# Expert block: top-four routing by eight-largest and position instructions, products of gate and up on DVE, weight transposes among the items

**Trace summary.** How to read it: one execution, slowest core, us unless ns; L and a number is a source line. 1 busy time by engine, 2 the same in 40 slices (tenths; PEclk the granted TensorE clock), 3 DMA queues, 4 the chain that set the end, 5 groups by cost and what they waited for, 6 DMA issues and landing times. The chain is left out here.

```text
span 856.7 us, 10825 instructions; the slowest of 8 cores (850.5 to 856.7 us)
## 1 busy us (share of the span) xinstructions
PE 645.0 (75%) x3625; PEld 386.3 (45%) x3625; DVE 534.9 (62%) x1432; ACT 365.4 (43%) x598; POOL 222.9 (26%) x280
## 2 busy tenths in 40 slices
PE   0999668999999996997996856795785515734985
PEld 0786454445445544775883431221352303521543
DVE  4466973777877764443876767652767668255613
ACT  1454445666666652332554410475432242210561
POOL 0200412444444432545642700000342204000000
PEclk9999877999999997998997876898687556667997
DMA  9100000000000000002000001000000000001000
GB/s 259 52 0 1 0 26 1 2 2 1 1 2 2 1 2 1 1 1 94 5 1 0 1 10 52 15 2 1 0 1 0 0 0 1 0 24 52 2 2 13
DMA packets 6527, 13.45 MB, mean 16 GB/s; under 512 B 1768, under 2 KB 5064, under 8 KB 6088
## 3 DMA queue, kind: packets, MB, share of 16 engines
q1 hardware_dynamic: 6040, 9.77, 3.5%
q10 hardware_dynamic: 432, 2.99, 1.3%
HBM read 9.25 MB, written 0.26 MB: 11 GB/s over the span
## 5 line engine op out<-in xcount | busy, mean ns | idle before, releaser
L1519 ACT ACTIVATE a_Pb<-PS 128x1024 f32<-128x1024 f32 (+3 forms) x64 | 53.7, 865 | 85.1 <-PE PS L1429 42.8
L1574 DVE TENSOR_REDUCE a_mx<-PS 128x1 f32<-128x512 f32 (+3 forms) x128 | 67.3, 581 | 34.7 <-PE PS L1412 21.1
L1410 PE MATMUL PS<-Ks,Qs 128*128 128x512 bf16 (+3 forms) x128 | 46.1, 402 | 21.1 <-issue 15.7
L476 ACT ACTIVATE r_gates<-PS,W 128x256 f32<-128x256 f32 x96 | 41.0, 474 | 47.1 <-PE PS L433 45.0
L1835 PE MATMUL PS<-XT,W 128*128 128x512 f32 (+1 forms) x112 | 60.8, 655 | 0.0
L2168 DVE TENSOR_TENSOR XN<-XN,PS 128x1024 f32<-128x1024 f32 x32 | 38.7, 1211 | 20.9 <-ACT ms_xt L1980 18.3
L427 PE MATMUL PS<-XT,W 128*128 128x256 f32 x192 | 50.0, 399 | 0.8 <-DMA own_slot<-own 0.8
L1427 PE MATMUL PS<-Qs,Ks 128*128 128x512 bf16 (+3 forms) x128 | 36.3, 359 | 16.2 <-issue 14.4
L433 PE MATMUL PS<-r_c,W 128*128 128x256 f32 x192 | 48.5, 390 | 0.0
L1987 ACT ACTIVATE XN<-PS 128x1024 f32<-128x1024 f32 x32 | 32.9, 1029 | 24.5 <-PE PS L1867 24.4
L1375 POOL CAST a_ms<-a_mx 128x16 bf16<-128x16 f32 x8 | 1.6, 196 | 154.4 <-DVE a_mx L1574 154.4
(11 more groups left out here) (398 smaller groups left out, 1634.5 us busy)
## 6 DMA issues: line engine op xcount, KB each, us to landing
W<-w ACTq DMA_DIRECT2D x1, 1900.0 KB, 18.1
W<-w SPq DMA_DIRECT2D x1, 1900.0 KB, 21.7
WE<-e SPq DMA_DIRECT2D x1, 1536.0 KB, 11.0
Qs<-a_qparts SPq DMA_DIRECT2D x48, 32.0 KB
Ks<-a_kparts SPq DMA_DIRECT2D x48, 32.0 KB
X<-x SPq DMA_DIRECT2D x2, 512.0 KB, 8.6
X<-x ACTq DMA_DIRECT2D x2, 512.0 KB, 9.3
r_w_raw<-q SPq DMA_DIRECT2D x1, 560.0 KB, 7.0
```

Of the source, the lines that this page charges most:

```text
L476: act.activation(gates[:, h_, k, :], banks[3 * h_ + k][:, 0:HALF], fn, bias=w(b)).then_inc(gate_ready, 1)
L1410: mm = pe.matmul(bank[:, 0:cols], Qs[:, h, qt * P:(qt + 1) * P], Ks[:, h, 0:cols], start=True, stop=not causal)
L1519: act.activation(Pb[:, kt % 2, 2 * pair:2 * pair + 2, q0:N], PS[:, 2 * pair:2 * pair + 2, q0:N], ACT.Exp).then_inc(exped, 1)
L1574: take(s, kind, n, lambda bank: dve.tensor_reduce(mx[:, s % 2, qt * JH + j:qt * JH + j + 1], bank[:, 0:cols], AX_X, ALU.max))
```

**Starting point.**

- median of 3 runs: 857.32 us (857.03 to 859.1)
- profiled execution, its own time: 858.53 us
- span of its slowest core: 856.7 us (cores 850.5 to 856.7)
- busy PE / DVE / ACT / POOL: 645.0 / 534.9 / 365.4 / 222.9 us
- first expert block, logits to last statistics: about 461 to 500 us
- second expert block: about 607 to 647 us
- granted clock, 467 to 485 us and 485 to 501 us: 0.97 and 0.79

**Computes.**

```python
# E = 16 experts, I = 64, 4 groups of 4, best 2 groups, best 4 experts
scores = jax.nn.sigmoid(xf @ gate_w.T)
sfc = scores + gate_bias
g_scores = jax.lax.top_k(sfc.reshape(n, NG, epg), 2)[0].sum(-1)
_, gidx = jax.lax.top_k(g_scores, TG)
...
_, topk_idx = jax.lax.top_k(masked, K)
topk_w = jnp.take_along_axis(scores, topk_idx, axis=1)
topk_w = topk_w / (topk_w.sum(-1, keepdims=True) + 1e-20) * 2.5
cw = (jax.nn.one_hot(topk_idx, E) * topk_w[..., None]).sum(1)
act = jax.nn.silu(hg) * hu            # all experts, all tokens
y = jnp.einsum('nei,ne,ehi->nh', act, cw, Wd)
shared = jax.nn.silu(xf @ Ws_g.T) * (xf @ Ws_u.T) @ Ws_d.T
```

**Modification.** Three parts. The four rounds of "find the largest, mark its first place, mask it" become one `max` (eight largest) and one `max_index` (their positions) for each of the four tokens, and a comparison with the numbers of the experts: 33 steps instead of 55. The product of SiLU and up is made by DVE, which reads up from PSUM; ScalarE's copy and POOL's multiplication go. DVE issues eight routing steps, and then five after each product; the weight transposes stand after item 7 instead of after item 8.

```diff
-        work, cand, hot, picked, cw = (sb(x, tk) for x in ("work", "cand", "hot", "picked", "cw"))
+        work, hot, picked, cw = (sb(x, tk) for x in ("work", "hot", "picked", "cw"))
+        best8, index8 = sb("best8", [P, TPG, 8]), sb("index8", [P, TPG, 8], U32)
+        first4, chosen = sb("first4", [P, TPG, TOPK]), sb("chosen", [P, TPG, TOPK, E])
         hi, lo = sb("hi", [P, TPG * NGRP, 2]), sb("lo", [P, TPG * NGRP, 2])
         g1, g2, gs, grank, gsel, gpen = (sb(x, [P, TPG * NGRP]) for x in ("g1", "g2", "gs", "grank", "gsel", "gpen"))
         beat, tie = sb("beat", [P, TPG, NGRP * NGRP]), sb("tie", [P, TPG, NGRP * NGRP])
-        best, first, total, rtotal = (sb(x, [P, TPG]) for x in ("best", "first", "total", "rtotal"))
+        total, rtotal = (sb(x, [P, TPG]) for x in ("total", "rtotal"))
...
-        sil, ups, hid = sb("sil", [P, 2, N]), sb("ups", [P, 2, N]), sb("hid", [P, 2, N])
+        sil, hid = sb("sil", [P, 2, N]), sb("hid", [P, 2, N])
...
                 if i >= 2:
-                    pe.wait_ge(up_copied, i - 1)
+
+                    pe.wait_ge(prod, i - 1)
                 pe.matmul(up_bank(i), weights(i, False), XT[:, :], start=True, stop=True).then_inc(gate_up, 1)
                 if i == 3:
 
                     pe.wait_ge(prod, 1)
                     to_tokens(pe, out_bank, product[:, 0, :], w("Wsd"), True, False)
-
-            pe.wait_ge(const, 3)
-            pe.wait_ge(r, ROUTE_STEPS)
-            for t in range(TPG):
-                mm = pe.transpose(select_bank(0)[0:96, :].bitcast(BF16)[:, t * P:(t + 1) * P], cws[:, t, :], idb[:, :])
-            mm.then_inc(wturned, 1)
+                if i == TURNED_AFTER:
+
+                    pe.wait_ge(const, 3)
+                    pe.wait_ge(r, ROUTE_STEPS)
+                    for t in range(TPG):
+                        mm = pe.transpose(select_bank(0)[0:96, :].bitcast(BF16)[:, t * P:(t + 1) * P], cws[:, t, :], idb[:, :])
+                    mm.then_inc(wturned, 1)
             pe.wait_ge(wcopied, 1)
...
                 act.activation(sil[:, i % 2, :], gate_bank(i), ACT.Silu).then_inc(silu_ready, 1)
-                act.wait_ge(gate_up, 2 * i + 2)
-                act.activation(ups[:, i % 2, :], up_bank(i), ACT.Copy).then_inc(up_copied, 1)
-            act.wait_ge(wturned, 1)
-            act.activation(cwT[0:96, :], select_bank(0)[0:96, :].bitcast(BF16)[:, 0:N], ACT.Copy).then_inc(wcopied, 1)
+                if i == TURNED_AFTER:
+                    act.wait_ge(wturned, 1)
+                    act.activation(cwT[0:96, :], select_bank(0)[0:96, :].bitcast(BF16)[:, 0:N], ACT.Copy).then_inc(wcopied, 1)
             prefetch_table(act, env, ACT.Sqrt)
...
-            for i in range(ITEMS):
-                pool.wait_ge(silu_ready, i + 1)
-                pool.wait_ge(up_copied, i + 1)
-                if i >= 1:
-
-                    pool.wait_ge(prod, i)
-                pool.tensor_tensor(product[:, i, :], sil[:, i % 2, :], ups[:, i % 2, :], ALU.mult).then_inc(prod, 1)
...
-            for k in range(TOPK):
-                step(dve.tensor_reduce(best[:, :], work[:, :, :], AX_X, ALU.max))
-                step(dve.tensor_tensor(cand[:, :, :], work[:, :, :], pert(best), ALU.is_equal))
-                step(dve.tensor_tensor(cand[:, :, :], cand[:, :, :], w("prio").unsqueeze(1).to_broadcast([P, TPG, E]), ALU.mult))
-                step(dve.tensor_reduce(first[:, :], cand[:, :, :], AX_X, ALU.max))
-                step(dve.tensor_tensor(hot[:, :, :], cand[:, :, :], pert(first), ALU.is_equal))
-
-                step(dve.tensor_copy(picked[:, :, :], hot[:, :, :]) if k == 0 else
-                           dve.tensor_tensor(picked[:, :, :], picked[:, :, :], hot[:, :, :], ALU.add))
-                if k < TOPK - 1:
-                    step(dve.scalar_tensor_tensor(work[:, :, :], hot[:, :, :], BIG, work[:, :, :], ALU.mult, ALU.add))
...
                 count[0] += 1
                 ins.then_inc(r, 1)
-                dve.wait_ge(r, count[0])
...
+                at = count[0]
+                yield
+                dve.wait_ge(r, at)
+
+            def route():
+                sc = scores[:, :, :]
+                dve.wait_ge(scored, 1)
+                yield from step(dve.tensor_tensor(work[:, :, :], sc, w("gateb").unsqueeze(1).to_broadcast([P, TPG, E]), ALU.add))
...
+                for t in range(TPG):
+                    top = dve.max(best8[:, t, :], work[:, t, :])
+                yield from step(top)
+                for t in range(TPG):
+                    at = dve.max_index(index8[:, t, :], best8[:, t, :], work[:, t, :])
+                yield from step(at)
+
+                place = first4[:, :, :].rearrange("p t k -> p (t k)").unsqueeze(2).to_broadcast([P, TPG * TOPK, E])
+                which = w("prio").unsqueeze(1).to_broadcast([P, TPG * TOPK, E])
+                yield from step(dve.tensor_scalar(first4[:, :, :], index8[:, :, 0:TOPK], -1.0, float(E), ALU.mult, ALU.add))
+                yield from step(dve.tensor_tensor(chosen[:, :, :, :].rearrange("p t k e -> p (t k) e"), which, place, ALU.is_equal))
+                yield from step(dve.tensor_reduce(picked[:, :, :], chosen[:, :, :, :].rearrange("p t k e -> p t e k"), AX_X, ALU.add))
+
...
+            def product_of(i):
+
+                dve.wait_ge(silu_ready, i + 1)
+                dve.wait_ge(gate_up, 2 * i + 2)
+                dve.tensor_tensor(product[:, i, :], sil[:, i % 2, :], up_bank(i), ALU.mult).then_inc(prod, 1)
+
+            routing = route()
+            for _ in range(ROUTE_FIRST):
+                next(routing)
+            for i in range(ITEMS):
+                product_of(i)
+                for _ in range(ROUTE_BETWEEN):
+                    next(routing, None)
+            in_turn(routing)
             assert count[0] == ROUTE_STEPS, count[0]
 
             dve.scalar_tensor_tensor(X[:, :, :], XN[:, :, :], 0.5, X[:, :, :], ALU.mult, ALU.add).then_inc(own, 1)
...
-ROUTE_STEPS = 1 + 7 + 9 + 7 * TOPK - 1 + 6 + 5
+ROUTE_FIRST, ROUTE_BETWEEN, TURNED_AFTER = 8, 5, 7
+ROUTE_STEPS = 1 + 7 + 9 + 5 + 6 + 5
```

More of the change, by code:

```diff
@@ L801, in mixture_of_experts @@
         gate_up = sem("gate_up")
-        silu_ready, up_copied = sem("silu"), sem("up_copied")
+        silu_ready = sem("silu")
         prod = sem("prod")
@@ L957, in _ @@
[L957 to L968, removed]
+                at = count[0]
[5 more added lines that the diff above has]
+                yield from step(dve.tensor_tensor(work[:, :, :], sc, w("gateb").unsqueeze(1).to_broadcast([P, TPG, E]), ALU.add))
+                pairs = work[:, :, :].rearrange("p t (g a b) -> p (t g) a b", g=NGRP, a=2)
+                a, b = pairs[:, :, :, 0:1].rearrange("p s a o -> p s (a o)"), pairs[:, :, :, 1:2].rearrange("p s a o -> p s (a o)")
+                yield from step(dve.tensor_tensor(hi[:, :, :], a, b, ALU.max))
+                yield from step(dve.tensor_tensor(lo[:, :, :], a, b, ALU.min))
+                col = lambda t, k: t[:, :, k:k + 1].rearrange("p s o -> p (s o)")
+                yield from step(dve.tensor_tensor(g1[:, :], col(hi, 0), col(hi, 1), ALU.max))
+                yield from step(dve.tensor_tensor(g2[:, :], col(hi, 0), col(hi, 1), ALU.min))
+                yield from step(dve.tensor_tensor(gs[:, :], col(lo, 0), col(lo, 1), ALU.max))
+                yield from step(dve.tensor_tensor(gsel[:, :], g2[:, :], gs[:, :], ALU.max))
+                yield from step(dve.tensor_tensor(gs[:, :], g1[:, :], gsel[:, :], ALU.add))
+                gv = gs[:, :].rearrange("p (t g) -> p t g", t=TPG)
+                mine = gv.unsqueeze(3).to_broadcast([P, TPG, NGRP, NGRP])
+                other = gv.unsqueeze(2).to_broadcast([P, TPG, NGRP, NGRP])
+                four = lambda t: t[:, :, :].rearrange("p t (a b) -> p t a b", a=NGRP)
+                yield from step(dve.tensor_tensor(four(beat), other, mine, ALU.is_gt))
+                yield from step(dve.tensor_tensor(four(tie), other, mine, ALU.is_equal))
+                yield from step(dve.tensor_tensor(tie[:, :, :], tie[:, :, :], w("lower4").unsqueeze(1).to_broadcast([P, TPG, NGRP * NGRP]), ALU.mult))
+                yield from step(dve.tensor_tensor(beat[:, :, :], beat[:, :, :], tie[:, :, :], ALU.add))
+                yield from step(dve.tensor_reduce(grank[:, :], four(beat).rearrange("p t a b -> p (t a) b"), AX_X, ALU.add))
+                yield from step(dve.tensor_scalar(gsel[:, :], grank[:, :], TOPG - 0.5, None, ALU.is_lt))
+                yield from step(dve.tensor_scalar(gpen[:, :], gsel[:, :], -1.0, -BIG, ALU.add, ALU.mult))
+                perg = lambda t: t[:, :].unsqueeze(2).to_broadcast([P, TPG * NGRP, EPG])
+                wv = work[:, :, :].rearrange("p t (g e) -> p (t g) e", g=NGRP)
+                yield from step(dve.tensor_tensor(wv, wv, perg(gsel), ALU.mult))
+                yield from step(dve.tensor_tensor(wv, wv, perg(gpen), ALU.add))
+                dve.wait_ge(zeroed, 1)
```

(14 more changed lines are left out.)

**Predicted.** DVE's routing chain, not PE, was taken to bound the end of gate and up; 5 us from earlier hidden products and 4.4 us from the clock sum to 9.4, some 8.8 likeliest, giving 848.5 us, range 846 to 853.

**Effect.** New time over old: 0.9916, so faster.

The kernel took 851.47 us (median of 5 runs, 848.47 to 852.26) against 857.32 us (856.89 to 859.1). The ratio is 0.9916, with a 95% interval of 0.9894 to 0.9938: 0.8% faster. Ratios here compare undisturbed runs alone, while medians are over all runs.

What follows compares the result with a forecast made beforehand.

Steps and rivals of the forecast that it cites:

- That routing, not PE, set the end of the stretch: Expert blocks, end of gate and up: PE sits idle 2.7 us because DVE's routing chain is still running.
- That DVE can carry nine products beside the routing: Expert blocks: DVE needs 2.0 us per item against PE's 1.72, yet routing ends near 477.5, before the transposes.
- the guess of 0.1 to 0.2 us each: Routing on DVE: assumed time of each eight-largest and position instruction, for which the profile had no row.
- A first hidden product 2.5 us earlier per block: End of gate and up: first hidden product starts at 483.75, 2.5 us earlier per block, 5 us for two.
- push the last up matmul back by 0.4 us: Transposes moved before item 8 add 0.4 us on PE, so up of item 8 ends at 482.3.
- Product and scaling: DVE after the last up matmul: product ends at 483.0, then residual scaling of 0.69 us, ending at 483.75.
- The clock's part, 2.2 us per block: Down stage: with a shorter PE gap the clock mostly holds, 9.7 instead of 11.9 us; 4.4 us in all.
- the sum: Both expert blocks: 5 us from earlier hidden products plus 4.4 us from the clock, 9.4 us; 8.8 taken as likeliest.

**Why the prediction was right on the gain, and where it was off.**

The forecast was 848.5 us, between 846 and 853; the measured 851.47 us lies 3 us above its likeliest value. That it is no further off is in part luck: the blocks gave more than forecast, and unchanged code behind them took more than that back.

**Main cause.** The routing chain of DVE ended 2.7 us after PE's last gate or up matmul and held up the whole down stage; cutting it from 55 to 33 steps takes it off the path: it now ends 2.9 us before PE comes to the transposes. Put into the old kernel alone, with products and transposes where they were, the short routing gave a ratio of 0.9921 (851.71 us), against 0.9916 (851.47 us) for the whole change. The long routing with the products on DVE gave 0.9995.

**That routing, not PE, set the end of the stretch** was right: the weight transposes, which had 2.71 us of idle time ahead of them, have none.

**That DVE can carry nine products beside the routing** was right: the routing was forecast to end 14.8 us after the first gate matmul and ended at 13.9, with four eight-largest instructions in 0.41 us and position pairs every 0.15 us, inside the guess of 0.1 to 0.2 us each. But no part of the gain is shown to come from the move. The kernel before paid for POOL's products in stretched steps, 7.6 us a block, and DVE now pays 6.2 us for them. With the short routing both are off the path: it ended at 12.0 us with the products on POOL and at 13.9 with them on DVE, and PE reached its last item later than either. The whole change with only the transposes put back last gave a ratio of 0.9885 (0.9854 to 0.9916), the short routing alone 0.9921 (0.9894 to 0.9948); the intervals overlap, so a gain of a microsecond or two by the products is neither shown nor excluded.

**A first hidden product 2.5 us earlier per block** was too little: it came 3.2 us earlier in the first block (23.54 to 20.35 us after the first gate matmul, the slowest cores compared) and 2.95 us in the second (24.04 to 21.09). The transposes did not push the last up matmul back by 0.4 us: the clock rose a little earlier in that run and a transpose group took only 0.2 us of PE's pace. Product and scaling followed each other every 0.60 us, not 0.69.

**The clock's part, 2.2 us per block,** was right in kind and size: the down stage fell from 11.94 to 9.69 us in the first block and from 12.18 to 9.69 in the second, with the clock at 1.00 (2.4 GHz) after a gap of 1.62 us, where it had been at 0.50 (1.2 GHz) after the gap of 2.71 us. Three filler matmuls in the old kernel's gap gave the same 9.7 us on a whole die, without the change. The length of the gap alone doesn't settle it: with the short routing alone, one core fell to 0.50 in its second block after gaps of 0.91 and 0.52 us, and its down stage took 12.55 us. By the Trainium skill, "TensorE: Matmul & The Clock Gate", Part 1, the array's clock is gated to 1.2 GHz when it has been idle and passes 2.4 GHz once busy; the trace agrees: the first eight down matmuls took 2.08 us at the lower level before and 1.16 us after, and eight later ones 1.05 us.

**The step that was off is the sum:** it ended at the blocks and took the code after them as unchanged. The two blocks gave 10.7 us, more than the 9.4 forecast, but the untouched attention between them went from 94.65 to 96.22 us and the ReLU block from 16.30 to 17.21 us. With smaller gains of 0.1 and 0.4 us in two other feed-forward blocks, 8.7 us were left at the last norm. In that attention the clock averaged 0.50 and 0.87 over two windows of 3 us before, and 0.50 and 0.65 after, with PE busy throughout: the clock rose later. In the ReLU block two windows of 2 us gave 0.50 and 0.94 before and 0.50 and 0.50 after, again with PE busy. That the clock is what differs in the attention is borne out by two cores of one and the same program (the change with the transposes last), 94.26 us at 0.61 and 1.00, and 96.42 us at 0.50 and 0.59. Why it falls out so on all eight cores of the kernel after, and on one core of 32 in the experiments, stays open. One thing goes with it: of the ten cores that ran the short routing with the first block's gate and up items at a clock of 1.00 once it had risen, nine lost time in the attention, and of the fourteen that met a clock of 0.81 there, none. So code that starts at another moment seems to meet the clock in another state; what sets that moment no run shows.

The sum left out the end of the kernel too. The last norm, a second ReLU block and the store took 19.6 us instead of 18.6, at a mean clock of 0.67 instead of 0.77. And the cores reached the first expert block, in code that the change doesn't touch, between 451.1 and 456.6 us before and between 451.4 and 456.6 us after, on the median 1.2 us later. That turns the 8.7 us at the last norm into 6.4 us between the median cores of the two profiled executions (853.1 to 846.8 us). The medians of the runs, where the slowest core counts, differ by 5.9 us; the ratio says 0.8%, or 7.2 us.

**What to carry to other kernels.**

Look for the engine that ends the wait, count its dependent steps, and cut those: fewer steps on a chain that is late are worth more than moving work between engines that pay for each other's work. A gap on PE can cost twice, once as idle time and once as the half clock after it, so price both. And do not book the sum of both as the kernel's gain: stages of unchanged code moved by up to 1.6 us here, as the clock rose in them at another moment.

**What the runs showed of the hardware.**

- A POOL product of 1.27 us held exactly one DVE step each time, nine of nine in the first block before: an instruction of 0.2 us took 0.87 to 1.22 and ended within 0.1 us of the product's end. A RECIPROCAL that ran within such a product kept its 0.18 us, a TENSOR_REDUCE its 0.22, and POOL's memsets held no routing step. The Trainium skill, "SBUF — State Buffer", section "SBUF: two separate sides", has VectorE and GpSimd share a port pair as an exclusive lock, which some VectorE instructions need and others don't; the trace agrees, with 1.01 us for a product of two SBUF tensors that takes 0.22 alone.
- Beside 0.5 and 1.0 the granted clock showed a third value, 0.81, between the two levels, in the expert blocks, while PE was busy. Gate and up matmuls then started 1.05 us apart instead of 0.86. In the run with the long routing and products on DVE, all four cores of one die had it in both expert blocks and no core of the other die. It appeared in all four experiments and in neither expert block of the profiled executions before and after, so it clouds comparisons of single executions, by 1.5 us a block where eight matmuls met it (8 x 0.19). The Trainium skill, "TensorE: Matmul & The Clock Gate", Part 1, tells of a peak-current limiter that takes a whole die to 13/16 of the clock, which is 0.81. The trace agrees in the value, and with the long routing also in the die. With the fillers, and with the transposes last, two cores of a die had it in one expert block in which the other two had not.
- MAX8 over 16 elements took 0.10 us and a load and find pair 0.15 us, both cheap beside a dependent step of 0.26.
